# A graph layer and a mixture of experts: x2 turned in 32x32 blocks by VectorE and DMAs, messages one unit sooner

## What was changed

- x2 is turned without PE in slots 1 to 31. DVE turns each 32x32 block (`turn_blocks`, unit 4), and 16 DMAs issued by SP (`move_blocks`, unit 4) carry the blocks to their partitions, each with 32 partitions x 8 runs of 32 elements of 4 bytes, so 256 runs of 128 bytes. ACT and DVE then make xh and xl from the tile x2T in SBUF, in unit 7 in place of unit 6. Slot 0 keeps the turnings on PE.
- The messages on PE stand in unit 1 in place of unit 2, x1 and its statistics on DVE in unit 1 in place of 2, its mean and variance in unit 2 in place of 3, the store of x1 in unit 2 in place of 3, and x2 on ACT in unit 3 in place of 4, ahead of the unit's second relu.
- The second half of ACT's norm of the next x moves from unit 3 to unit 2, the first half ahead of unit 2's second relu.

```diff
--- before.py
+++ after.py
@@ -59,6 +59,9 @@
     NW = 2 * E
     N_CONST, N_LATE = 9, 13
     N_WARM = 24
+    BLK = 32
+    NB = P // BLK
+    MOVED = NB * NB * 16
     assert N == P and D == W1.shape[2] == 2 * P and R == 512 and NQ == 32 and E == 8
 
     x1_dram = nc.dram_tensor("x1_scratch", [NQ, N, QD], F32, kind="Internal").ap()
@@ -148,6 +151,8 @@
             line_pad_x = sba("line_pad_x", [P, 8])
             xh = [sba("xh0", [P, HW], F32R), xh1]
             xl = [sba("xl0", [P, HW], F32R), xl1]
+            x2_blocks = sba("x2_blocks", [P, HW])
+            x2T = sba("x2T", [P, HW])
 
         w_bcast = sb("w_bcast", [P, E, N])
         w_diag = sb("w_diag", [P, E, N])
@@ -198,7 +203,9 @@
         s_x1st = sem("x1_stored")
         s_x2 = sem("x2_ready")
         s_acc = sem("x2_summed")
-        s_xT = sem("x2_transposed")
+        s_xT = sem("first_x2_transposed")
+        s_xb = sem("x2_blocks_turned")
+        s_xd = sem("x2_blocks_moved")
         s_xh = sem("x2T_hi_ready")
         s_xl = sem("x2T_lo_ready")
         s_l1 = sem("layer1_psum")
@@ -320,6 +327,18 @@
                 sp.wait_ge(s_x1, s + 1)
                 sp.dma_start(x1_dram[bass.ds(s, 1), :, :].rearrange("a n c -> n (a c)"),
                              x_ring[:, par].rearrange("p q d -> p (q d)")).then_inc(s_x1st, 16)
+
+            def move_blocks(s):
+
+                if some(s - 2):
+                    sp.wait_ge(s_xl, s * KC)
+                sp.wait_ge(s_xb, s)
+                for i in range(NB):
+                    for j in range(NB):
+                        src = x2_blocks[i * BLK:(i + 1) * BLK, :].rearrange("p (k d) -> p k d", d=P)
+                        dst = x2T[j * BLK:(j + 1) * BLK, :].rearrange("p (k n) -> p k n", n=P)
+                        sp.dma_start(dst[:, :, i * BLK:(i + 1) * BLK],
+                                     src[:, :, j * BLK:(j + 1) * BLK]).then_inc(s_xd, 16)
 
             def load_z2(n, slot):
                 sp.dma_start(z2d[:, slot, :],
@@ -354,8 +373,10 @@
                 for u in range(E):
                     if some(u0 + u - 2):
                         spill(u0 + u - 2, u % 2)
-                    if u == 3 and some(s, NQ):
+                    if u == 2 and some(s, NQ):
                         store_x1(s, par)
+                    if u == 4 and some(s - 1) and some(s, NQ):
+                        move_blocks(s)
                     if u == 6 and some(s, NQ) and some(s + 2, NQ):
 
                         sp.wait_ge(s_x1st, s * 16 + 16)
@@ -367,7 +388,7 @@
 
                         sp.wait_ge(s_x1st, NQ * 16)
                         sp.wait_ge(s_acc, NQ + 1)
-                        sp.wait_ge(s_xT, NQ * KC)
+                        sp.wait_ge(s_xl, NQ * KC)
                         sp.wait_ge(s_zst[0], NQ * 16)
                         sp.wait_ge(s_zst[1], NQ * 16)
                         for n in range(ZRING):
@@ -511,12 +532,19 @@
                         act.wait_ge(s_zst[e % 2], v // 2 * 16 if isinstance(v, int) else v * 8 - 8 * (e % 2))
                     relu(z2[:, e % 2, c * R:(c + 1) * R], 2 + c, 1, e, c).then_inc(s_z2, 1)
 
+            def first_x_hi(c):
+
+                act.wait_ge(s_xT, c + 1)
+                nc.scalar.activation(xh[0][:, c * R:(c + 1) * R], bank[:, 7 - c, :], ACT.Copy).then_inc(s_xh, 1)
+
             def x_hi(t, par, c):
 
-                act.wait_ge(s_xT, t * KC + c + 1)
+                act.wait_ge(s_xd, t * MOVED)
                 if some(t - 2):
                     act.wait_ge(s_l1, (t - 1) * (E * KC))
-                nc.scalar.activation(xh[par][:, c * R:(c + 1) * R], bank[:, 7 - c, :], ACT.Copy).then_inc(s_xh, 1)
+                src = x2T[:].rearrange("p (q c n) -> p q c n", c=KC, n=N)[:, :, c, :]
+                nc.scalar.activation(xh[par][:, c * R:(c + 1) * R].rearrange("p (q n) -> p q n", n=N), src,
+                                     ACT.Copy).then_inc(s_xh, 1)
 
             def norm1(s, par, half):
 
@@ -534,7 +562,9 @@
                 act.wait_ge(s_rs[1], s + 1)
                 if some(s - 1):
                     act.wait_ge(s_acc, s + 1)
-                    act.wait_ge(s_xT, s * KC)
+                    act.wait_ge(s_xT, KC)
+                if some(s - 2):
+                    act.wait_ge(s_xb, s - 1)
                 for q in range(Q):
                     ins = nc.scalar.activation(x2_buf[:, q, :], x_ring[:, par, q, :], ACT.Identity,
                                                bias=shift2[:, par, q:q + 1], scale=rstd2[:, par, q:q + 1])
@@ -595,9 +625,16 @@
                         relu1(u0 + u, u)
                     if u == 0 and some(s, NQ):
                         copy_mixT(s)
-                    if u == 6 and some(s, NQ):
+                    if u == 6 and at(s, 0):
+                        first_x_hi(0)
+                        first_x_hi(1)
+                    if u == 7 and some(s - 1) and some(s, NQ):
                         x_hi(s, par, 0)
                         x_hi(s, par, 1)
+                    if u == 2 and some(s + 1, NQ):
+                        norm1(s + 1, 1 - par, 0)
+                    if u == 3 and some(s, NQ):
+                        norm2(s, par)
                     if u == 3 and at(s, NQ):
                         act.wait_ge(s_soft, 2)
                         nc.scalar.activation(expo[:], bank[:, 6, 0:E], ACT.Exp, bias=neg_max[:],
@@ -608,10 +645,8 @@
                                              ACT.Copy).then_inc(s_wb[1], 1)
                     if some(u0 + u - 2):
                         relu2(u0 + u - 2, (u - 2) % E)
-                    if u in (2, 3) and some(s + 1, NQ):
-                        norm1(s + 1, 1 - par, u - 2)
-                    if u == 4 and some(s, NQ):
-                        norm2(s, par)
+                    if u == 2 and some(s + 1, NQ):
+                        norm1(s + 1, 1 - par, 1)
                     if u == 6 and some(s + 1, NQ):
                         sigmoid(s + 1, 1 - par)
                         mix_in(s + 1, 1 - par)
@@ -784,11 +819,27 @@
                 nc.vector.tensor_tensor(acc[:], acc[:], x2_buf[:].rearrange("p q d -> p (q d)"),
                                         ALU.add).then_inc(s_acc, 1)
 
+            def turn_blocks(s):
+
+                dve.wait_ge(s_x2, s + 1)
+                if some(s - 2):
+                    dve.wait_ge(s_xd, (s - 1) * MOVED)
+                nc.vector.transpose(x2_blocks[:], x2_buf[:].rearrange("p q d -> p (q d)")).then_inc(s_xb, 1)
+
+            def first_x_lo(c):
+
+                dve.wait_ge(s_xh, c + 1)
+                cols = slice(c * R, (c + 1) * R)
+                nc.vector.tensor_tensor(xl[0][:, cols], bank[:, 7 - c, :], xh[0][:, cols].bitcast(F32),
+                                        ALU.subtract).then_inc(s_xl, 1)
+
             def x_lo(t, par, c):
 
                 dve.wait_ge(s_xh, t * KC + c + 1)
                 cols = slice(c * R, (c + 1) * R)
-                nc.vector.tensor_tensor(xl[par][:, cols], bank[:, 7 - c, :], xh[par][:, cols].bitcast(F32),
+                src = x2T[:].rearrange("p (q c n) -> p q c n", c=KC, n=N)[:, :, c, :]
+                nc.vector.tensor_tensor(xl[par][:, cols].rearrange("p (q n) -> p q n", n=N), src,
+                                        xh[par][:, cols].bitcast(F32).rearrange("p (q n) -> p q n", n=N),
                                         ALU.subtract).then_inc(s_xl, 1)
 
             def split1(u, par):
@@ -806,32 +857,37 @@
                 for u in range(E):
                     if u == 1 and some(s + 1, NQ):
                         stats_done(0, s + 1)
-                    if u == 3 and some(s, NQ):
+                    if u == 7 and some(s - 1) and some(s, NQ):
+                        x_lo(s, par, 0)
+                        x_lo(s, par, 1)
+                    if u == 2 and some(s, NQ):
                         stats_done(1, s)
                     if some(u0 + u):
                         split1(u0 + u, u % 2)
                     if u == 1 and some(s + 1, NQ):
                         mean_var(0, mv1[:, 1 - par])
-                    if u == 3 and some(s, NQ):
+                    if u == 2 and some(s, NQ):
                         mean_var(1, mv2[:, par])
                     if u == 0 and some(s, NQ):
                         seed_out(s, par)
                     if u == 0 and some(s + 1, NQ):
                         dve.wait_ge(s_x[1 - par], half_count(s + 1, 1 - par))
                         stats(0, x_ring[:, 1 - par], s + 1)
-                    if u == 2 and some(s, NQ):
+                    if u == 1 and some(s, NQ):
                         make_x1(s, par)
                         dve.wait_ge(s_x1, s + 1)
                         stats(1, x_ring[:, par], s)
+                    if u == 4 and some(s - 1) and some(s, NQ):
+                        turn_blocks(s)
                     if u in GATES and some(s + 1, NQ):
                         gate_logits(s + 1, 1 - par, *GATES[u])
```

(27 more changed lines are left out.)

## The computation

```python
# x: (128, 128, 256), adj: (128, 128); 8 experts with 256x256 weights W1, W2, Wo
def gnn(h, adj_in, adj_out, ...):                 # h = layernorm(x)
    h_in  = einsum('mn,bnd->bmd', origin * adj_in, h)
    h_out = einsum('mn,bnd->bmd', origin.T * adj_out, h)
    msg_in   = (h_in + edge_bias) * sigmoid(h @ gate_weight + bias_gate)
    msg_out  = (h_out + out_edge_bias) * sigmoid(h @ out_gate_weight + out_bias_gate)
    msg_loop = h * sigmoid(h @ loop_gate)
    return relu(msg_in + msg_out + msg_loop)

def ffn(x, ...):                                  # x = layernorm(x1)
    w = softmax(mean(x, axis=0) @ Wr + br)        # weights of the experts, one row for each f
    h = einsum('bfd,edh->bfeh', x, W1) + b1
    h = relu(bn(h, g1, be1, m1, v1))
    h = einsum('bfeh,ehk->bfek', h, W2) + b2
    h = relu(bn(h, g2, be2, m2, v2))
    y = einsum('bfeh,ehd->bfed', h, Wo) + bo
    return einsum('bfed,fe->bfd', y, w)

x1 = x + gnn(layernorm(x), adj, adj, ...)
out = x1 + ffn(layernorm(x1), ...)                # layernorm(x1) is called x2 here
```

## The kernel as it stood

| | us |
|---|---|
| median of 3 runs | 2264.69 (2263.77 to 2265.12) |
| the profiled execution's own time | 2264.49 |
| its span, from first to last instruction | 2262.7 |
| PE busy | 2231.3 (99%) |
| PE weight loads (overlap with PE) | 1885.9 (83%) |
| DVE busy | 1631.4 (72%) |
| ACT busy | 1413.5 (62%) |
| GpSimd busy | 126.4 (6%) |
| mean granted TensorE clock, of full speed | 0.993 |

### Profiler output for the unedited kernel

The page is one execution under the profiler, slowest core; times in us unless marked ns, Lnnn a source line. Parts: engine busy times, 40 slices in busy tenths (PEclk is TensorE's granted clock), DMA queues, the critical chain, the costliest instruction groups (busy, mean ns, idle before and its releaser), DMA issues.

```text
span 2262.7 us, 34647 instructions
## 1 busy us (share of the span) xinstructions
PE 2231.3 (99%) x10974; PEld 1885.9 (83%) x10974; DVE 1631.4 (72%) x2891; ACT 1413.5 (62%) x2047; POOL 126.4 (6%) x268
## 2 busy tenths in 40 slices
PE   5999999999999999999999999999999999999999
PEld 4888888888888888888888888878888888888888
DVE  7766666666666666666666666647888888889887
ACT  4777666776676766777677766665545454545454
POOL 2100001000010000100010000000000000000000
PEclk7999999999999999999999999999999999999999
DMA  3323223232232322232232322246777777777775
GB/s 117 123 115 116 111 102 121 111 121 103 110 121 103 120 111 105 118 118 114 102 121 111 115 108 112 109 168 204 228 240 232 236 230 238 232 236 237 237 236 176
DMA packets 125361, 343.09 MB, mean 152 GB/s; under 512 B 11498, under 2 KB 51602, under 8 KB 125330
## 3 DMA queue, kind: packets, MB, share of 16 engines
q1 hardware_dynamic: 123762, 341.78, 42.9%
q10 hardware_dynamic: 1568, 0.92, 0.2%
HBM read 174.88 MB, written 167.77 MB: 151 GB/s over the span
## 4 chain that ended last, share of the span: by engine, by line
PE 97%; DVE 0%; ACT 0%; issue 0%; DVEq 0%
PE bank L1097 21%; PE bank L977 20%; PE bank L979 20%; PE bank L984 20%; PE bank L1105 11%; PE bank L969 2%; PE bank L951 1%; PE bank L961 1%; DVE h1l L801 0%; DVE h1h L799 0%; ACT x_buf L539 0%; DVE w_parts L710 0%; PE bank L1014 0%; PE bank L1033 0%; ACT h2h L585 0%
## 5 line engine op out<-in xcount | busy, mean ns | idle before, releaser
L495 ACT ACTIVATE z<-bank,bn_shift,bn_scale 128x512 f32<-128x512 f32 x1024 | 785.6, 777 | 458.8 <-PE bank L984 455.8
L799 DVE CAST h1h<-z 128x1024 fp32r<-128x1024 f32 x256 | 177.4, 693 | 511.8 <-PE bank L984 509.1
L1097 PE MATMUL bank<-w_parts,h2h 128*128 128x512 f32 x2048 | 512.8, 392 | 0.0
L585 ACT ACTIVATE h2h<-z2d 128x1024 fp32r<-128x1024 f32 x256 | 271.1, 1059 | 299.8 <-PE bank L1105 251.4
L1097 PEld LDWEIGHTS bank<-w_parts,h2h 128*128 128x128 f32 x2048 | 368.4, 189 | 65.9
L977 PE MATMUL bank<-h1h,w_parts 128*128 128x512 f32 x1024 | 411.0, 401 | 0.4 <-ACT z L495 0.4
L977 PE MATMUL bank<-xh,w_parts 128*128 128x512 f32 x1024 | 399.6, 390 | 0.7 <-ACT xh L519 0.7
L979 PE MATMUL bank<-h1h,w_parts 128*128 128x512 f32 x1024 | 399.4, 390 | 0.0
L979 PE MATMUL bank<-xh,w_parts 128*128 128x512 f32 x1024 | 399.1, 390 | 0.0
L864 DVE TENSOR_TENSOR h2l<-z2d,h2h 128x1024 fp32r<-128x1024 f32 x256 | 313.0, 1223 | 82.3 <-ACT h2h L585 82.1
L801 DVE TENSOR_TENSOR h1l<-z,h1h 128x1024 fp32r<-128x1024 f32 x256 | 313.9, 1226 | 8.7
(11 more groups left out here) (93 smaller groups left out, 1393.2 us busy)
## 6 DMA issues: line engine op xcount, KB each, us to landing
z_scratch<-z SPq DMA_DIRECT2D x256, 512.0 KB, 2.6
z2d<-z_scratch SPq DMA_DIRECT2D x256, 512.0 KB, 4.1
x_ring<-in_x_dram SPq DMA_DIRECT2D x32, 512.0 KB, 4.2
x_scratch<-x_ring SPq DMA_DIRECT2D x32, 512.0 KB, 3.4
x_in<-x_scratch SPq DMA_DIRECT2D x32, 512.0 KB, 4.8
out_dram<-x_out SPq DMA_DIRECT2D x31, 512.0 KB, 4.8
w_raw<-in_L_ffn_W_dram SPq DMA_DIRECT2D x16, 256.0 KB, 2.9
w_raw<-in_L_ffn_Wo_dram SPq DMA_DIRECT2D x8, 256.0 KB, 3.5
```

Source lines behind the costliest of these rows:

```text
L495: return nc.scalar.activation(z, bank[:, b, :], ACT.Relu, bias=bn_shift[:, layer, i:i + 1], scale=bn_scale[:, layer, i:i + 1])
L585: nc.scalar.activation(h2h[:, e % 2, :], z2d[:, e % ZRING, :], ACT.Copy).then_inc(s_h2h, 1)
L799: nc.vector.tensor_copy(h1h[:, par], z1[:, par]).then_inc(s_h1h, 1)
L1097: nc.tensor.matmul(bank[:, first + q, :].rearrange("p (k d) -> p k d", d=D), h2h[:, e % 2, cols], w_parts[:, :, 2, o:o + D], start=False, ...
```

## Expected

PE was taken to bound the kernel, its matmuls without a gap. Turnings removed, -27.6 us, and the wait at the messages, +34 to +40, gave net +7 to +13 us: 2275 us, range 2263 to 2325, leaning to late DMAs.

## On the chip

The edit cost 1.3% of the run time.

| | us |
|---|---|
| before, median of 4 runs | 2264.68 (2263.77 to 2265.12) |
| after, median of 4 runs | 2293.72 (2292.07 to 2294.8) |
| ratio | 1.0129, 95% interval 1.0115 to 1.0142 |
| span of the profiled execution | 2293.0 (before 2262.7) |
| PE busy | 2221.7, 97% (before 2231.3, 99%) |

PE's busy time falls by 9.6 us and the kernel takes 29 us more, so PE now stands. (The 9.6 are not what PE's queue saves: overlapped matmuls count once, and the last one ahead of a stand counts in full.) The granted clock is 0.993 in both, and 1.00 in both from 649.2 to 1100 us, so it takes no part inside the slots.

The account below looks back on a forecast made before the run.

Parts of the forecast that it names:

- The turnings on PE cost 0.89 us a slot, 27.6 us in 31 slots.: PE's queue, start of a slot: removing the eight turnings of x2 saves 0.89 us in each of 31 slots, -27.6 us.
- PE stands at the messages for 1.0 us, 1.1 to 1.3 with signal and restart, 34 to 40 us in all.: After layer 1 of unit 1: PE arrives at 840.72, DVE's second edge bias ends at 841.73; +34 to +40 us.
- The DMAs have 11.9 us and need 10.0, so they are in time.: DVE's unit 4 split to PE's need of x2: 11.9 us; sixteen issues at 0.46 plus landing of 2.6 take 10.0.
- the sum: PE's queue over 31 slots: -27.6 us for turnings, +34 to +40 for messages, net +7 to +13 us.
- DVE and ACT have room for the rest.: DVE and ACT throughout: the remaining work of the change fits on them; no size given.
- The other side: the bias comes out in time, about 2237 us.: At the messages: second bias out before PE arrives, no wait, only the turnings' saving left, about 2237 us; chance of faster 0.12.
- The stated margin of 1.9 us: Block DMAs of x2: 11.9 us available against 10.0 needed, said to hold narrowly; each microsecond of lateness costs 31 us.
- the likeliest case: Whole kernel: 2275 us, slower by 0.45%; chance of slower 0.79.
- slow packets of 128 bytes: Block DMAs of x2: packets of this size had no row; if slow, each microsecond of lateness costs 31 us.

## Looking back

### Why the prediction had the direction and the main cause, and a third of the size

The main cause of the slower kernel is that PE comes to the messages before DVE has put the second edge bias into PSUM. With only the messages half of the change made, the kernel took 2304.1 us against 2264.4, 39.7 more; with the whole change, and only the bias moved ahead of unit 0's split on DVE, it took 2255.4 against 2293.7, 38.3 less.

- **"The turnings on PE cost 0.89 us a slot, 27.6 us in 31 slots."** Right. With the bias moved ahead and half of the block DMAs left out, where neither wait is left, the kernel took 2237.3 us, 27.1 under before. That the freed time counts in full follows from the trace of before, where PE has no gap around the turnings.
- **"PE stands at the messages for 1.0 us, 1.1 to 1.3 with signal and restart, 34 to 40 us in all."** Right. The trace shows 1.15 us of standing and 0.08 of slower messages in a slot; a slot with this half of the change alone is 1.27 longer; in the times 38.3 to 40.2 us. The reading behind it needs no run: in the trace of before, the bias ended at 841.73 us and PE passed the place where the messages now stand at 840.72.
- **"The DMAs have 11.9 us and need 10.0, so they are in time."** This step failed, and it is why the sum gave +10 us where +29 were measured. The mechanism of a deadline was right, and the term was mis-sized: 16 issues on SP took 10.44 us (0.65 each) and not 7.4. The 0.46 had been taken from small DMAs of another shape at the start of the kernel. The landing of 2.0 us was 0.6 less than had been taken from a spill, and the blocks reached ACT 12.0 us after the turning's end, 0.3 too late. PE lost 0.4 us in each slot. Half of the DMAs left out gave back 16.2 us (18.1 with the bias moved), of which about 11.5 are the 28 middle slots at 0.41 us.
- **"DVE and ACT have room for the rest."** Right in the middle slots: DVE's turning took 1.24 us, and between 600 and 1200 us PE waited for nothing but the second bias and the late blocks. But what stands behind the blocks in the queue of SP was left out of the sum. In the last slot four weight loads and a spill stood behind the 16 issues, ACT waited 5.62 us to reuse the spill's source, and PE 3.43. After that stand the granted clock was 0.52 for 3.4 us, which cost some 1.7 us more. With half of the block DMAs left out there is neither, and the last slot is 6.2 us shorter.
- **"The other side: the bias comes out in time, about 2237 us."** It did not happen in this kernel. With the bias moved ahead, the kernel took 2255.4 us, and 2237.3 only with half of the DMAs gone as well. So this rival had the same hole: even without the wait at the messages, late blocks keep 18.1 us.

The sum closes: 39.7 us for the messages, 27.1 saved and 16.2 to 18.1 for the DMAs give +28.8 to +30.7 us, and +29.0 was measured (+29.3 against the runs of the kernel before that were made with the experiments).

The stated margin of 1.9 us rested on a price for the issues with no row of its own kind. The prediction called it narrow and let its range lean to late DMAs, but the likeliest case held nothing for it. The reason that it gave for the risk, slow packets of 128 bytes, was not what happened: whole block DMAs landed 2.0 us after their issue, sooner than the 2.6 in the sum, and it was the 16 issues that took too long.

On the DMAs' share the Trainium skill bears in two places. "DMA: Bandwidth & Descriptors", section "Issuing engines are not separate DMA queues", says that the time a sequencer takes to initiate a DMA is usually small relative to the DMA itself. Here a single issue is nearly a third of it, 0.61 us against 2.0 to the landing, and 16 in a row took 10.44 us, five times one landing. The same page, section "Why small descriptors are slow (HBM only)", says that transfers within SBUF do not suffer from small descriptors as those of HBM do. The engines were not what made the blocks late: from 836 to 842 us, with only block DMAs under way, they were busy to 32%. But the trace does not bear the sentence out in full. They moved 49 GB/s in that stretch, which would be some 150 GB/s at full share, an estimate; from 844.4 to 847.0 us, with spills and a load of x under way, they moved 349 GB/s at 99%. The measurement decides here, with the reserve that no run has long runs within SBUF to compare with.

What stays open: why one such issue takes 0.61 us. Halving its runs left it at 0.60. How much of the spill's lateness in the last slot is due to the weight loads ahead of it stays open too. Whether issuing a part of the blocks from another engine, or the turning a unit sooner, would bring them in time was not tried.

### What to carry to other kernels

Before moving a piece of work ahead on the bounding engine, note the time at which that engine would reach the new place and the end of every input it needs there, the last in-order producer above all; the difference is paid in every pass of the loop. Here one such input cost 39 us, and putting its producer into idle time of DVE, two lines, turned a kernel that was 1.3% slower than before into one that was 0.4% faster. When work is taken off the bounding engine and handed to many small DMAs, add up the issues on the one queue that makes them, by a row of the same shape, and look at what waits behind them there.

### What the runs showed of the hardware that was not expected

The time that SP takes for one DMA issue did not go by its bytes: 0.33 us for a spill of 512 KB (128 partitions, one run of 4 KB each), 0.41 for a load of x of 512 KB (128 x 4 runs), 0.42 for 8 KB (16 runs), but 0.61 for a block DMA of 32 KB within SBUF (32 partitions x 8 runs) and 0.60 for one of 16 KB (32 x 4 runs). From one block DMA's start to the next it was 0.65 us. Whether the count of partitions, the runs in each, or both ends lying in SBUF makes the difference, the runs here do not tell.

A stand of 3.4 us on TensorE cost more than its own length. With stands of 3.43 and 3.61 us in the last slot, in two kernels, the granted clock was at the lower level, 1.2 GHz, for 3.4 and 6.8 us, and matmuls of 512 columns started 0.43 us apart in place of 0.23. After the stands of 1.15 us in each slot the granted clock stayed at 1.00.
